# A first-pass epilogue moved into the pass: sums turned, added to the features and centred block by block, with the deviation folded into the first layer's scale

### What is the reference?

```python
# N = 6250 nodes, D = 64 features, 206250 edges sorted by dst, 32 relations
def _layernorm(x, eps=1e-05):
    m = jnp.mean(x, axis=-1, keepdims=True)
    v = jnp.var(x, axis=-1, keepdims=True)
    return (x - m) / jnp.sqrt(v + eps)

# L0: relational sum.  L1: three GCN layers, self-loops added, and a projection.
x = _layernorm(x + L0(x, weight, src, dst, edge_type))     # <- the change is in this line's end
x = _layernorm(x + L1(x, edge_index, Ws, bs, W_out, b_out))
x = _layernorm(x + L2(x, edge_index, edge_weight, ...))    # edge MLP, sum, GRU
x = _layernorm(x + L3(x, edge_index, weight, bias))        # one GCN layer
# L0:
per_node_rel = segment_sum(feat[src], dst * R + etypes);  out = einsum('nri,rio->no', per_node_rel, weight)
# L1, each layer:
h = x @ Ws[i];  x = relu(segment_sum(dinv[src] * dinv[dst] * h[src], dst) + bs[i])
```

### What does the change do?

- In every round i from 1 on, after tile 12's place in the round, block i-1 is finished inside the first pass: VectorE copies its 65 x 128 sums (after 12 tiles), TensorE turns them into the unused part of a sum bank (at tile 15), VectorE adds them to the block's rows of x, copies out the degree column, sums each row (tile 17) and subtracts the mean (tile 19); ScalarE squares the rows and accumulates the squares of a row (before its step 13).
- x is therefore loaded at the start of the pass, and VectorE waits for it before round 1.
- The test of the counts and the branch come right after the pass. On the dense path a new block of program, `last_block_and_scales`, does the same for block 48 and the small 128 x 49 work (degrees, roots, variances) for all blocks; it starts the loads of the first counts and of attr and does not wait for them. The turning of all blocks, the degrees block, the wait for the loads and the whole layer norm are gone from this path; the Else path has them.
- x stays centred but not divided by the deviation: 1/deviation is multiplied into the scale of the first layer (`dinv_s[:, 0]`), and x itself is multiplied by it later, before the bias of the projection is added to it, as one more 128 x 3136 operation of VectorE.

```diff
@@ -61,6 +61,8 @@
 LAST0 = ET - (NB - 1) * RING0
 LATE = 10
 TAIL = 27
+TURN = LATE + 5
+NORMED = 13
 PAIRS = NB // 2
 assert NB == 2 * PAIRS + 1 and PAIRS >= 3
 assert 2 * THIRD < LAST0 <= RING0
@@ -224,6 +226,9 @@
     t.weights_landed, t.weights_made, t.step = sem("weights_landed"), sem("weights_made"), sem("tail_step")
     t.slices_landed, t.multiplied, t.added = sem("slices_landed"), sem("partial_multiplied"), sem("partial_added")
     t.projected, t.scaled = sem("sums_projected"), sem("sums_scaled")
+    n = m.norm = Mem()
+    n.taken, n.placed, n.totalled, n.centred = sem("sums_taken"), sem("sums_added"), sem("row_totals"), sem("rows_centred")
+    n.step, n.turned_last, n.rooted = sem("norm_step"), sem("last_turned"), sem("roots")
     w = m.tables = Mem()
     w.turned, w.placed = sem("pairs_turned"), sem("pairs_placed")
     w.source, w.source_copied = sem("source_rows"), [sem("dve_source_copied"), sem("act_source_copied")]
@@ -614,6 +619,8 @@
         stored, stored0 = m.stored[0:2], m.stores[0:2]
         m.stores[0], m.stores[1] = m.stores[0] + 16 * ((NC + 1) // 2), m.stores[1] + 16 * (NC // 2)
         over_summed, checked = sem("over_summed"), sem("checked")
+        norm = m.norm
+        taken_sums, x_flat = m.tmp.rearrange("p b d -> p (b d)")[0:D + 1, 0:P], m.x.rearrange("p b d -> p (b d)")
         block = ctx.enter_context(nc.Block())
 
         def wait(e, sem, count):
@@ -653,9 +660,16 @@
                          sums.rearrange("p (q h n) -> p q h n", n=PAIR, q=SLOTS),
                          saturate=False).then_inc(kept, 1)
 
+            def square(i):
+                j = i - 1
+                act.wait_ge(norm.centred, i)
+                act.activation(m.tmp[:, 4, :], x_flat[:, bass.ds(j * D, D)], ACT.Square, accum_out=m.st[1][:, bass.ds(j, 1)])
+
             def iteration(i, k):
                 more = not (isinstance(i, int) and i == last)
                 for v in range(GROUP):
+                    if k and v == 13:
+                        square(i)
                     keep(i, v, m.ring[:, k // PER % 2, :, k % PER * P:(k % PER + 1) * P] if more else ring_last(m, 0))
                     if more and v in (5, 10, 15):
                         restage(i + 1, (v - 5) // 5)
@@ -709,6 +723,9 @@
                 pe.wait_ge(landed[u], 16 * i + 16)
                 pe.wait_ge(compared, 3 * i + u // THIRD + 1)
                 wait(pe, added, g - 2)
+                if u == TURN and not (isinstance(i, int) and i == 0):
+                    pe.wait_ge(norm.taken, i)
+                    nc.tensor.matmul(m.ps[:, u % 3, P:P + D + 1], taken_sums, m.ident[0:D + 1, 0:D + 1], start=True, stop=True)
                 nc.tensor.matmul(m.ps[0:D + 1, u % 3, 0:P], feat[:, u, :], onehot[:, u, :], start=True,
                                  stop=True).then_inc(summed, 1)
 
@@ -761,6 +778,26 @@
                 window = m.acc[0:D + 1, bass.ds(base, P)]
                 dve.tensor_tensor(window, window, m.ps[0:D + 1, u % 3, 0:P], ALU.add).then_inc(added, 1)
 
+            def chain(i, u):
+                j = i - 1
+                g = i * RING0 + u
+                rows, total = x_flat[:, bass.ds(j * D, D)], m.st[0][:, bass.ds(j, 1)]
+                if u == LATE + 2:
+                    wait(dve, added, g)
+                    dve.tensor_copy(taken_sums, m.acc[0:D + 1, bass.ds(j * P, P)]).then_inc(norm.taken, 1)
+                    dve.wait_ge(norm.taken, i)
+                if u == TURN:
+                    dve.wait_ge(summed, g + 1)
+                    dve.tensor_copy(m.deg[:, bass.ds(j, 1)], m.ps[:, u % 3, P + D:P + D + 1])
+                    dve.tensor_tensor(rows, rows, m.ps[:, u % 3, P:P + D], ALU.add).then_inc(norm.placed, 1)
+                if u == TURN + 2:
+                    dve.wait_ge(norm.placed, i)
+                    dve.tensor_reduce(total, rows, axis=AX.X, op=ALU.add).then_inc(norm.totalled, 1)
+                if u == TURN + 4:
+                    dve.wait_ge(norm.totalled, i)
+                    dve.scalar_tensor_tensor(rows, total.broadcast_to([P, D]), -1.0 / D, rows, op0=ALU.mult, op1=ALU.add
+                                             ).then_inc(norm.centred, 1)
+
             def iteration(i):
 
                 more = not (isinstance(i, int) and i == last)
@@ -771,6 +808,8 @@
                     for u in beside(v, tiles_of(i)):
                         if u % THIRD == 0:
                             bases = load(dve, i * RING0 + u, min(THIRD, tiles_of(i) - u))
+                        if not (isinstance(i, int) and i == 0):
+                            chain(i, u)
                         add(i, u, bases[u % THIRD])
                         if u % THIRD == THIRD - 1 and more:
                             compare(i + 1, u // THIRD)
@@ -786,6 +825,7 @@
                 compare(0, h)
             keys(0, 0)
             iteration(0)
+            dve.wait_ge(m.loaded, m.loads + 16)
             with dve.Fori(1, last) as i:
                 iteration(i)
             iteration(last)
@@ -798,12 +838,12 @@
 
         @block.sync
         def _(sp):
+            sp.wait_ge(bank_turned, len(banks))
+            sp.dma_start(m.x[:], x_rows).then_inc(m.loaded, 16)
             for c in range(NC):
                 sp.wait_ge(kept, GROUP * min(PER * c + PER, NB))
                 words = PER * NB * P // 4 if c + 1 < NC else NB * P // 4
                 sp.dma_start(counts[c], m.ring_words[:, c % 2, 0:words]).then_inc(stored[c % 2], 16)
-                if c == 1:
-                    sp.dma_start(m.x[:], x_rows).then_inc(m.loaded, 16)
             for k in range(2):
                 sp.wait_ge(stored[k], stored0[k] + 16 * ((NC + 1 - k) // 2))
     s.passes, s.landings, s.stagings, s.clearings = 1, NB, 3 * NB, 2
@@ -944,6 +984,8 @@
                 rest(c - 1, 0, c - 1)
         rest(NC - 1, 0, NC - 1)
         dve.wait_ge(s.united, groups0 + NC)
+        dve.tensor_tensor(m.x[:], m.x[:], per_node(m.st[2]), ALU.mult).then_inc(m.norm.step, 1)
+        dve.wait_ge(m.norm.step, NORMED + 1)
         dve.tensor_tensor(m.x[:], m.x[:], per_feature(m.bout[:]), ALU.add)
         for k, (l, c) in enumerate(chunks):
             n = blocks_of(c)
@@ -1942,6 +1988,63 @@
                 sp.wait_ge(stored, stored0 + 32)
 
 
+def last_block_and_scales(nc, m, counts, attr):
+
+    step, turned, rooted = m.norm.step, m.norm.turned_last, m.norm.rooted
+    j = NB - 1
+    taken, rows, total = m.tmp.rearrange("p b d -> p (b d)")[0:D + 1, 0:P], m.x[:, j, :], m.st[0][:, j:j + 1]
+    plus, most, plus_root, most_root, most_unit, variance, deviation = (m.tmp[:, 8 + k, 0:NB] for k in range(7))
+    with nc.Block() as block:
+        @block.sync
+        def _(sp):
+            sp.dma_start(m.ring_words[:, 0, :], counts[0]).then_inc(m.dense.arrived[0], 16)
+            sp.dma_start(m.attr[:], attr).then_inc(m.loaded, 16)
+
+        @block.tensor
+        def _(pe):
+            pe.wait_ge(step, 1)
+            nc.tensor.matmul(m.ps[:, 0, 0:D + 1], taken, m.ident[0:D + 1, 0:D + 1], start=True, stop=True).then_inc(turned, 1)
+
+        @block.scalar
+        def _(act):
+            act.wait_ge(step, 6)
+            act.activation(plus_root, plus, ACT.Sqrt).then_inc(rooted, 1)
+            act.activation(most_root, most, ACT.Sqrt).then_inc(rooted, 1)
+            act.wait_ge(step, 7)
+            act.activation(m.tmp[:, 4, :], rows, ACT.Square, accum_out=m.st[1][:, j:j + 1]).then_inc(rooted, 1)
+            act.wait_ge(step, 8)
+            act.activation(deviation, variance, ACT.Sqrt).then_inc(rooted, 1)
+
+        @block.vector
+        def _(dve):
+            dve.tensor_copy(taken, m.acc[0:D + 1, j * P:(j + 1) * P]).then_inc(step, 1)
+            dve.wait_ge(turned, 1)
+            dve.tensor_tensor(rows, rows, m.ps[:, 0, 0:D], ALU.add).then_inc(step, 1)
+            dve.tensor_copy(m.deg[:, j:j + 1], m.ps[:, 0, D:D + 1]).then_inc(step, 1)
+            dve.wait_ge(step, 2)
+            dve.tensor_reduce(total, rows, axis=AX.X, op=ALU.add).then_inc(step, 1)
+            dve.wait_ge(step, 3)
+            dve.tensor_scalar(plus, m.deg[:], 1.0, None, ALU.add).then_inc(step, 1)
+            dve.tensor_scalar(most, m.deg[:], 1.0, None, ALU.max).then_inc(step, 1)
+            dve.wait_ge(step, 4)
+            dve.scalar_tensor_tensor(rows, total.broadcast_to([P, D]), -1.0 / D, rows, op0=ALU.mult, op1=ALU.add
+                                     ).then_inc(step, 1)
+            dve.wait_ge(rooted, 3)
+            dve.tensor_scalar(variance, m.st[1][:], 1.0 / D, EPS, ALU.mult, ALU.add).then_inc(step, 1)
+            dve.reciprocal(m.dinv1[:], plus_root).then_inc(step, 1)
+            dve.reciprocal(most_unit, most_root).then_inc(step, 1)
+            dve.wait_ge(rooted, 4)
+            dve.reciprocal(m.st[2][:], deviation).then_inc(step, 1)
+            dve.wait_ge(step, 10)
+            dve.scalar_tensor_tensor(m.dinv3[:], m.deg[:], 0.0, most_unit, op0=ALU.is_gt, op1=ALU.mult).then_inc(step, 1)
```

(36 more changed lines are left out.)

### What does the profiler show before the change?

One profiled execution on the slowest core, in us unless ns is written; L12 is line 12 of the kernel. 1 busy time (PEld: TensorE's weight loads), 2 busy tenths in 40 slices (PEclk: granted clock), 3 DMA queues, 4 the chain that ended last, 5 costly groups with the idle time before them and its releaser, 6 DMA issues. The chain is left out here.

```text
span 4850.6 us, 106159 instructions
## 1 busy us (share of the span) xinstructions
PE 3645.0 (75%) x21919; PEld 2590.0 (53%) x21919; DVE 3108.1 (64%) x7896; ACT 2408.0 (50%) x6369; POOL 3097.2 (64%) x3284
## 2 busy tenths in 40 slices
PE   5666666666666666667999688888888888888885
PEld 2333333333333333334555577777777777777774
DVE  4777777777777777774111466666666767676665
ACT  5566666666666666662110154444444544444442
POOL 4377777777777777770000177777777777777772
PEclk9755555555555555557999799999999999999997
DMA  9521222122122212225666244444444444444442
GB/s 348 195 53 26 66 53 52 28 53 53 27 53 53 53 27 53 53 53 201 273 267 251 75 126 135 120 134 119 135 121 133 122 133 122 129 123 123 134 121 71
DMA packets 419593, 541.47 MB, mean 112 GB/s; under 512 B 91772, under 2 KB 352092, under 8 KB 406540
## 3 DMA queue, kind: packets, MB, share of 16 engines
q1 hardware_dynamic: 313916, 373.10, 22.8%
q0 software_dynamic: 105168, 162.77, 14.8%
HBM read 436.74 MB, written 98.81 MB: 110 GB/s over the span
## 5 line engine op out<-in xcount | busy, mean ns | idle before, releaser
L1513 POOL DMA_INDIRECT store<-p_table,store x1612 | 1522.4, 944 | 1059.9 <-ACT store L1436 570.3
L688 POOL DMA_INDIRECT store<-rel_table,store x1612 | 1521.1, 944 | 552.4 <-issue 490.9
L712 PE MATMUL ps<-store 128*65 128x128 f32 x3224 | 1053.5, 439 | 488.6 <-DMA store<-rel_table,store 342.9
L712 PEld LDWEIGHTS ps<-store 128*65 128x65 f32 x3224 | 499.8, 213 | 855.8 <-DVE arena L762 597.6
L1672 DVE SCALAR_TENSOR_TENSOR arena<-ps,attr,store 128x128 f32<-128x128 f32 x1612 | 561.6, 349 | 394.9 <-DMA store<-p_table,store 303.3
L1568 PE MATMUL ps<-arena,ident 128*128 128x128 f32 x3224 | 687.8, 296 | 164.2 <-DVE arena L1672 150.8
L652 ACT CAST arena<-ps 128x392 fp8e4<-128x392 f32 x784 | 800.1, 1020 | 0.0
L762 DVE TENSOR_TENSOR arena<-arena,ps 65x128 f32 x1612 | 450.5, 279 | 539.4 <-PE ps L712 412.2
L650 ACT ACTIVATE arena<-ps,less 128x392 bf16<-128x392 f32 x784 | 460.6, 587 | 636.5 <-PE ps L703 585.6
L1448 ACT ACTIVATE store<-ps 128x128 f32<-128x128 f32 x1612 | 451.4, 280 | 645.6 <-PE ps L1571 597.4
L1578 PE MATMUL ps<-arena,store 128*128 128x128 f32 x3224 | 665.4, 289 | 100.5 <-DVE arena L1680 62.6
(11 more groups left out here) (218 smaller groups left out, 3267.9 us busy)
## 6 DMA issues: line engine op xcount, KB each, us to landing
arena<-counts SPq DMA_DIRECT2D x36, 3136.0 KB, 10.3
arena<-q_table SPq DMA_DIRECT2D x1612, 64.0 KB
rel_table<-arena SPq DMA_DIRECT2D x49, 1024.0 KB, 5.9
counts<-arena SPq DMA_DIRECT2D x12, 3136.0 KB
arena<-counts SPq DMA_DIRECT2D x24, 1536.0 KB
store<-rel_table,store POOLq DMA_INDIRECT x1612
store<-p_table,store POOLq DMA_INDIRECT x1612
arena<-last_counts SPq DMA_DIRECT2D x3, 784.0 KB, 4.4
```

The lines of the kernel that those rows point to most:

```text
L688: pool.indirect_dma_start(feat[:, u, 0:D], None, table, bass.IndirectOffsetOnAxis(ap=stage[:, u:u + 1], axis=0)).then_inc(landed[u], 16)
L712: nc.tensor.matmul(m.ps[0:D + 1, u % 3, 0:P], feat[:, u, :], onehot[:, u, :], start=True, stop=True).then_inc(summed, 1)
L1513: pool.indirect_dma_start(feat[:, u, :], None, p_table, bass.IndirectOffsetOnAxis(ap=stage[:, u:u + 1], axis=0)).then_inc(landed[u], 16)
```

### What were the times without the change?

| | us |
|---|---|
| median of 3 runs | 4854.61 (4851.52 to 4866.37) |
| the profiled execution, its own time | 4852.92 |
| its span in the trace | 4850.6 |
| first pass, 180 to 2190 us of the trace: VectorE, ScalarE, GpSimd, TensorE busy | 1472.4, 1272.4, 1519.2, 1313.1 |
| from the last sum added (2195.72) to the first product of the dense layers (2248.33) | 52.6 |

### What happened to the run time?

Faster: a run takes 0.64% less time than it did.

The changed kernel takes 4825.64 us (median of 4 runs, 4821.11 to 4831.74) against 4855.29 us before (4 runs, 4851.52 to 4866.37): ratio 0.9936, 95% interval 0.9916 to 0.9956, 29.65 us less. The profiled execution took 4831.74 us, the slowest of the four, with a span of 4830.1 us.

The account below looks back on a forecast made before the run. GpSimd's gathers were taken to pace the first pass, with nothing overlapping behind it. Dense products start 38 us earlier, less 1 us for clock and waits: 4854.6 - 37 = 4817.5 us, range 4811 to 4830.

Parts of the forecast that it names:

- predicted were 38: Between the last add of the pass and the first dense product: products start near 2210 instead of 2248.33, 38 us earlier.
- the pass absorbs the work: First pass: about 2 us of added work a round fits into TensorE's wait of about 7 us for gathered rows.
- the pass should end where it does now: End of the first pass: GpSimd paces it without waiting for buffers, so the added work leaves its end unmoved.
- the counts are the later event: Before the first dense product: rows ready at 2208, first counts issued at 2198.76 land after 10.3 us, at 2209 to 2210.
- the extra multiplication of 128 x 3136 is hidden: Dense layers: the added 3.42 us multiplication falls under the products of the first chunk.
- The 1 us for the clock: Whole kernel: an allowance of 1 us for the clock and for wait time.
- The feared case: First pass: new chain breaks the lockstep, 1 us lost per round, 49 us outweigh 38, about 4866 us; slower chance 0.03.

### Why was the prediction right, and what it left out?

The prediction was 4817.5 us (4811 to 4830), faster by 37 us (4854.6 less 37 is 4817.6; the sum is off by 0.1); measured were 4825.64 us, 29.65 us less, and 34.8 us less (4826.98 against 4861.78) in a repeat.

**The main cause: work that nothing overlapped went under a pass that has room for it.** From the last gather of the first pass to the first dense product the kernel took 56.8 us before and 18.2 us after, 38.6 us less; predicted were 38, with the pass as long as before. With the turning, adding and centring of all blocks put back behind the pass and everything else left as changed, the stretch is 50.95 us and the kernel takes 4856.7 us, no faster than before within its interval (ratio 0.9984 to 1.0006). So 32.5 us of the 38.3 us that the repeat gains there are the overlap; the folded deviation, the fewer barriers and the loads not waited for are worth 5.8 us. The repeat is 29.7 us faster than the kernel with the work put back, which is the overlap less the 2.7 us that the work costs inside the pass.

**That the pass absorbs the work: right in size, not to the last microsecond.** The prediction took 2 us of added work a round against 7 us in which TensorE waits for gathered rows, and let the pass end where it did. VectorE's five added operations are 1.0 us a round, and its wait for TensorE fell from 409.5 to 353.0 us. But the pass grew by 2.85 us. GpSimd never waited for a buffer, as the prediction said; still one gather of a round was held up, 0.058 us on average over the rounds, 2.7 us in 47 of them. The operation of VectorE that subtracts the mean from the rows is the only one of the pass with both operands in SBUF, the memory of the rows and gathered tiles (every other one with two operands reads one from PSUM, the memory of TensorE's products). With its row total moved to PSUM, and the operation as close to the gather as before, no gather was late; with the added work taken out none was either, and the pass was 2.75 us shorter than in the repeat. The step that failed is "the pass should end where it does now": it counted waits for semaphores, and this delay is none.

The Trainium skill, "SBUF — State Buffer", section "Who interferes with whom", says that a VectorE instruction with two SBUF inputs contends with a GpSimd instruction that reads SBUF, and one with at most one SBUF input, outside the 2-port modes, does not. Both halves agree with the runs here where the operation meets the first 0.2 us of a gather: up to 0.25 us of delay with both operands in SBUF, none with one of them in PSUM. The gather does read SBUF, its row numbers. But 130 such operations that began later in a gather cost nothing, and the operation itself took 0.21 us wherever it began, so the delay fell on the gather alone.

**That the counts are the later event: right, with terms that cancelled.** The operands of the first dense product were forecast for 2208 us of the trace and were ready at 2208.26, which is luck: the first load of counts went out 3.4 us later than forecast, and the small operations took 4.2 us (6 estimated) and the way from them to the first scaled and rounded rows 2.1 us (3 estimated). The counts came at 2212.30, 10.2 us after their issue, a duration that was forecast well. Their issue was late, at 2202.14 instead of 2198.76: 2.6 us by the later end of the pass, and 0.8 us because the test and the branch in front of it took 4.15 us and not 3.3. So the forecast of 2210 was early by 2.3 us. A shorter chain of small operations would have gained nothing here, while an earlier issue of this load has up to 4 us to gain; that was not tried.

**That the extra multiplication of 128 x 3136 is hidden: right.** It ran from 2216.5 us on, under the first products. From the first dense product to the first table store lie 482.03 us before and 482.08 us after.

**The 1 us for the clock: too small a place for it.** At the first dense products the clock cost 0.5 us more than before (48 products in 12.31 instead of 11.82 us). It matters 480 us later. When TensorE starts the products of the two tables behind the second layer norm, the granted clock has been 1.2 GHz for about 35 us: it fell while TensorE ran products of 64 x 64, and the last 19 us TensorE was idle; it reached 2.4 GHz 4 to 6 us into these products in three of eight traces and 33 us into them in five. The stretch then takes 27 or 40 us, and both lengths appear for the changed kernel. The profiled pair happened to have one of each, which hides 12.8 us of the gain: its spans differ by 20.5 us, the medians by 29.65, and the start of the dense products by 36.0. The other executions behind the medians have no trace, so it is not shown how much of their shortfall against 36.0 us is the clock. The range of the prediction was wide enough for this; its reasons did not contain it.

**The feared case** (each round losing 1 us, 4866 us in all) did not come. It was nearest in the kernel that had the added work in the pass and the old work behind it: 4868.2 against 4861.8 us, 0.13 us a round, nearly all of it at that one gather.

### What carries over to other kernels?

When one engine paces a loop and never waits, work on the other engines is cheap there, and a serial stretch behind the loop is the place to take it from; check whether each block's part is final early enough in the loop. The added operations still need a look at what they share with the pacing engine outside the semaphores: under this GpSimd loop of gathers a VectorE operation was free with one operand in PSUM, or with both in SBUF when it began 0.2 us or more into a gather. Before a pair of traces is read as the effect of a change, build the ledger by stretch: parts with unchanged code must come out equal, and where they do not (12.8 us here) a repeat tells chance from effect.

### What was not expected of the hardware?

- A VectorE operation of 0.21 us with both operands in SBUF lengthens a gather on GpSimd from 0.94 us to as much as 1.20 us if it is running in the first 0.2 us of it, and not at all later. A 65 x 128 copy from SBUF to SBUF (0.21 us) does not: 33 of them began 0.10 to 0.19 us into a gather, where the operation with two operands cost 0.12 to 0.21 us on average, and the gaps stayed at 1.248 us.
- The same products at the same place of one program ran at 1.2 GHz for 3.6 to 5.6 us (three traces) or for 33.2 to 33.5 us (five traces), with TensorE busy in both.
- The pace of GpSimd's gathers differs between executions, from 1.2483 to 1.2508 us each, also on one chip (in the kernel with the added work alone and in the repeat): 4 us over a pass of 1612.
